# Idle TensorE products beside the first norm: three short ones for each long one

**Profiler page.** One profiled execution on the slowest core, in us unless ns is written; L12 is line 12 of the kernel. 1 busy time (PEld: TensorE's weight loads), 2 busy tenths in 40 slices (PEclk: granted clock), 3 DMA queues, 4 the chain that ended last, 5 costly groups with the idle time before them and its releaser, 6 DMA issues.

```text
span 281.4 us, 3677 instructions; the slowest of 8 cores (280.8 to 281.4 us)
## 1 busy us (share of the span) xinstructions
PE 271.9 (97%) x1209; PEld 222.9 (79%) x1209; DVE 206.8 (73%) x335; ACT 171.8 (61%) x214; POOL 161.8 (57%) x144
## 2 busy tenths in 40 slices
PE   7899999999999999999999999999999999999992
PEld 5677778888888888888888888888888887777892
DVE  2788798978869858985995898588755959684242
ACT  3568768877667767776775777565444897133001
POOL 7764497778847546763766567294344598331002
PEclk9999999999999999999999999999999999999997
DMA  6940400052014206113230601231002000000034
GB/s 178 304 161 2 112 1 2 3 131 38 19 47 86 56 1 132 13 47 82 53 56 2 130 1 23 49 83 6 15 1 19 1 21 0 0 0 3 0 149 151
DMA packets 15235, 15.35 MB, mean 55 GB/s; under 512 B 8048, under 2 KB 9328, under 8 KB 15216
## 3 DMA queue, kind: packets, MB, share of 16 engines
q1 hardware_dynamic: 14944, 14.85, 22.4%
q10 hardware_dynamic: 272, 0.26, 0.3%
HBM read 7.41 MB, written 2.13 MB: 34 GB/s over the span
## 4 chain that ended last, share of the span: by engine, by line
PE 91%; DVE 3%; DMA 2%; issue 1%; SPq 0%; DVEq 0%
PE ob L856 11%; PE st L830 10%; PE st L837 10%; PE ob L852 10%; PE ring L819 10%; PE ob L853 10%; PE ring L275 4%; PE ring L276 4%; PE ring L277 4%; DMA x<-x 2%; PE st L1149 1%; PE st L1156 1%; PE st L1150 1%; DVE nmax L1241 1%; PE st L275 1%; PE st L896 1%
## 5 line engine op out<-in xcount | busy, mean ns | idle before, releaser
L540 POOL TENSOR_TENSOR pl<-pf,ph 128x512 fp32r<-128x512 f32 x64 | 85.0, 1331 | 65.5 <-ACT ph L684 64.4
L1241 DVE TENSOR_REDUCE nmax<-ring 128x1 f32<-128x512 f32 x120 | 79.9, 682 | 18.6 <-PE ring L819 17.4
L684 ACT ACTIVATE ph<-st 128x1024 fp32r<-128x1024 f32 x64 | 65.7, 1026 | 34.3 <-PE ob L856 34.3
L681 ACT ACTIVATE pf<-st 128x1024 f32<-128x1024 f32 x64 | 65.8, 1028 | 19.1 <-PE st L837 12.8
L1164 DVE TENSOR_TENSOR pl<-pf,ph 128x512 fp32r<-128x512 f32 x64 | 68.5, 1072 | 1.9 <-ACT ph L684 1.0
L830 PE MATMUL st<-qa,ka 128*128 128x512 f32 x128 | 51.0, 399 | 0.0
L856 PE MATMUL ob<-pl,v 128*128 128x512 f32 x128 | 50.5, 395 | 0.5 <-DVE pl L1164 0.5
L837 PE MATMUL st<-qb,kb 65*128 65x512 f32 x128 | 50.9, 397 | 0.0
L852 PE MATMUL ob<-ph,v 128*128 128x512 f32 x128 | 50.6, 395 | 0.0
L853 PE MATMUL ob<-ph,v 128*128 128x512 f32 x128 | 50.2, 392 | 0.0
L819 PE MATMUL ring<-ka,qa 128*128 128x512 f32 x120 | 48.7, 409 | 0.6 <-DVE nmax L1241 0.6
(11 more groups left out here) (226 smaller groups left out, 376.1 us busy)
## 6 DMA issues: line engine op xcount, KB each, us to landing
qa<-qs SPq DMA_DIRECT2D x28, 128.0 KB, 4.0
qb<-qs SPq DMA_DIRECT2D x14, 128.0 KB, 3.7
rbc<-bounce SPq DMA_DIRECT2D x14, 128.0 KB, 5.0
out<-x SPq DMA_DIRECT2D x7, 256.0 KB, 2.3
x<-x SPq DMA_DIRECT2D x3, 512.0 KB, 7.6
wo_raw<-out_w SPq DMA_DIRECT2D x4, 256.0 KB, 5.4
wo_raw<-query_w SPq DMA_DIRECT2D x1, 768.0 KB, 11.0
core_raw<-core_w SPq DMA_DIRECT2D x1, 576.0 KB, 11.8
```

Source lines behind the costliest of these rows:

```text
L540: pool.tensor_tensor(pl[:, g % 2, cols], pf[:, g % 2, cols], ph[:, g % 2, cols].bitcast(F32), ALU.subtract).then_inc(low_pool, 1)
L681: act.activation(pf[:, g % 2, :], scores, ACT.Exp).then_inc(exp_full, 1)
L684: act.activation(ph[:, g % 2, :], scores, ACT.Exp).then_inc(exp_hi, 1)
L1241: dve.tensor_reduce(nmax2[:, t, j:j + 1], ring_bank(item), AX.X, ALU.max, negate=True).then_inc(max_read, 1)
```

**Old kernel.**

| what | us |
|---|---|
| median of 3 runs (lowest, highest) | 284.4 (283.94, 300.32) |
| span of the profiled execution, slowest core (all cores) | 281.4 (280.8 to 281.4) |
| TensorE busy in it | 271.9 (97%) |
| VectorE busy | 206.8 (73%) |
| ScalarE busy | 171.8 (61%) |
| GpSimd busy | 161.8 (57%) |

**Computes.**

```python
def _L0_conv_ref(x, query_proj, key_proj, value_proj, out_proj):
    rx = x.reshape(B, C, -1).transpose(0, 2, 1)
    q = jnp.einsum('bnd,hkd->bnhk', rx, query_proj)      # 8 heads of 64
    k = jnp.einsum('bmd,dk->bmk', rx, key_proj)          # one key for all heads
    attn = jax.nn.softmax(jnp.einsum('bnhk,bmk->bnhm', q, k), axis=-1)
    v = jnp.einsum('bmd,dv->bmv', rx, value_proj)
    o = jnp.einsum('bnhm,bmv->bnhv', attn, v)
    return jnp.einsum('bnhv,dhv->bnd', o, out_proj).reshape(s)
...
x = x + _L0_conv_ref(_gn(x), ...)
x = x + _L1_conv_ref(_gn(x), ...)    # a 3x3 convolution of rank 128, and a bias
```

**Change tried.** Each idle product of 512 columns beside the norm becomes three, of 130, 130 and 66 columns, with another block of the same tile of ones as weights and as moving data. The nine ahead of the norm stay as they were.

```diff
     WARM_FIRST, WARM_BESIDE_NORM = 9, (2, 6, 2, 2, 1, 1, 1)
+    SHORT_PRODUCTS = (P + 2, P + 2, KD + 2)
...
             def warm_beside_norm(n):
-                warm_up(WARM_BESIDE_NORM[n], st_bank[3])
+
+                for _ in range(WARM_BESIDE_NORM[n]):
+                    for cols in SHORT_PRODUCTS:
+                        pe.matmul(st_bank[3][:, 0:cols], v1[:, 1, :],
+                                  v1[:, 2:4, :].rearrange("p m n -> p (m n)")[:, 0:cols], start=True, stop=True)
```

**Estimate beforehand.** The prediction took TensorE, 97% busy, to bound the kernel, with the norm's chain on it from 9.3 us. Seven triples on that chain added 0.4 us, handed on to the end: 284.9 us, between 283.8 and 287.8 us.

**After the run.** The edit cost 1.9% of the run time.

| | before | after |
|---|---|---|
| median us (lowest, highest) | 284.17 (283.84, 300.32; 4 runs) | 289.28 (288.58, 290.63; 4 runs) |
| ratio | | 1.0194, 95% interval 1.0168 to 1.022 |
| profiled execution: its time, span of the slowest core | span 281.4 | 290.63, span 288.9 |
| spans of all cores in it | 280.8 to 281.4 | 284.6 to 288.9 |
| TensorE busy | 271.9 (97%) | 280.4 (97%) |

The change costs 1.9%, about 5 us. Every time is the slowest core's; the device time lies about 1.7 us above that core's span. Executions in the chip's slower state are left out of the ratios; 300.32 is one. The profiled execution after the change is the slowest of its four, 1.35 us above the median.

A forecast was written before the change was run, and what follows sets the result against it.

The forecast's parts named there:

- The first eight triples lie in the shadow of the load of x: Start of the norm: the first eight idle products hide behind the 6.85 us load, with about 0.9 us idle behind them.
- Each of the last seven costs 0.06 us more: Idle products on the norm's chain: three short ones take 0.29 us, 0.06 more than a long one; seven make +0.4 us.
- Nothing behind the norm changes: After the norm: work stays the same, and TensorE, 97% busy, hands the shift on to the end.
- The strongest way to slower: Over 2% slower, chance 0.05: short products at quarter column rate, and TensorE back at its first products' rate; 290.5 us.
- a quarter of the column rate: Short products beside the norm: 0.54 us a triple, 2.2 us over the last seven, 0.8 us by earlier ones overrunning.
- a fall of the clock for 3 us: Sparser work lets TensorE fall back to the rate of its first products for some 3 us of work.
- the overrun of the first eight triples: Within the slower case: at quarter rate the earlier triples overrun their gap behind the load of x, costing 0.8 us.
- The range: Whole kernel time: between 283.8 and 287.8 us, with chance 0.94 for within 2%.

**Why the prediction was wrong.**

The main cause: with three short products for each idle product of 512 columns, TensorE is at its lower level, 1.2 GHz, for 7 to 15 us of the norm, by core, and at that level the idle products themselves become the chain. On the slowest core it ran 512-column products every 0.43 us as late as 19 us, where the kernel before ran them every 0.23 us from about 6 us on, and eight triples took 5.12 us in front of the second tile's statistics. Neither the lower level nor the triples' length does it alone. With no idle products beside the norm the lower level lasted to about 16 us on the slowest core, and the kernel took only 0.8 us more than before. With triples only in the last seven of the fifteen places the clock had risen on most cores, and they cost 1.1 us. The whole change costs 5.1 us (284.17 to 289.28), and triples in the first eight places alone 4.5 us (284.27 to 288.78).

- **The first eight triples lie in the shadow of the load of x, so that only the last seven can move the end.** Wrong, and the step that failed. It took the durations of 512-column products at the full rate and left the triples at that rate. At the full rate it holds: with triples in these places alone, the three cores that ran at the upper level from 7 us on spanned 280.6 to 280.8 us, no more than before. But in the same execution four cores that had not risen and one that fell spanned 284.0 to 286.8 us, and this kernel's median was 288.78 us.
- **Each of the last seven costs 0.06 us more, 0.4 us in all.** The right mechanism (a weight load for every product, whatever its columns) with a size somewhat low: a triple takes 0.33 us at the full rate, not 0.29, against 0.23 us for a long one, 0.7 us in all. At half rate it takes 0.64 us. The 66-column product was put at 0.07 us by its columns; but the weight loads come evenly every 0.11 us, whatever the columns, so it too costs 0.11 us. That the 0.11 us of the four 128-column products it was read from came out right is partly luck: those have weights of 64 columns, not 128. These seven alone measured 1.1 us; part of it may come from three cores whose clock rose late and which spanned 282.8 to 283.6 us in the profile. By its own numbers the forecast would be 284.8 us (284.4 + 0.4), not 284.9.
- **Nothing behind the norm changes.** Right: from the fourth sum of statistics to the first scores the slowest core took 14.96 us after and 14.91 before, and the shift of 7.6 us came out at the end as 7.5 us.
- **The strongest way to slower**, given 0.05, was a quarter of the column rate together with a fall of the clock for 3 us. The quarter rate is not there: triples of 326 and of 512 columns take the same 0.33 to 0.34 us. The fall is there and is much longer: of the eight profiled cores four fell at about 8 to 9 us and were back at 16 to 22 us; four did not rise before 17 us. Its own prices would also have given 1.6 us for the overrun of the first eight triples (8 x 0.31 less the gap of 0.92), not 0.8. That a core might not rise in time at all was not considered. Nine products in 4.04 us ahead of the norm showed that TensorE starts at half rate, and in the trace before two of the eight cores rose only at 7 to 8 us, among the products under change.
- **The range** ended at 287.8 us. Its rows were of one core; the time is the slowest of eight. With triples widened to 512 columns, seven of eight profiled cores spanned 280.8 to 282.4 us (280.8 to 281.4 before), and the time was still 1.9% longer, in that execution by one core that missed the early rise.

The Trainium skill, "TensorE: Matmul & The Clock Gate", section "What's actually happening", states that the throttled rate is the default and that activity releases it. The traces agree: the cores profiled here begin with 512-column products 0.43 us apart, and the kernel before is at 0.23 us by 8 us.

What stays open: what exactly about the triples the clock answers to. With triples of 130, 130 and 66 columns in all places four of four risen cores fell, and with them in the first eight places one of four; with 172, 170 and 170 columns none of seven fell, but one core rose only at about 18 us; with pairs of 256 all eight rose and stayed. That is what the profiled executions show, one of each kernel; a rule between these is not shown. Nor is there a trace of a core that kept the clock with the whole change, though two of its 32 spans, 281.0 and 281.4 us, are no longer than before.

**What to carry to other kernels.**

The form of an idle product that is to keep TensorE's clock up matters, and is worth a run of its own: here splitting each in two of 256 columns cost 0.15%, splitting it in three 1.9% (with 326 columns in all and with 512), and leaving it out 0.4%. Such filler stands in the engine's line, so price it at half rate as well, and ask what happens on a core whose clock is late: the slowest of eight sets the time. In the profile, take the level from the spacing of equal products, core by core; a mean granted clock of 0.997 hid 21 us at half rate.

**What the runs showed of the hardware.**

- Weight loads of 128 x 128 fp32r, each with a product behind it, came evenly every 0.11 us at the upper level and every 0.21 us at the lower (a triple in 0.33 and in 0.64 us), whether the products had 66, 130 or 172 columns. The Trainium skill, "TensorE: Matmul & The Clock Gate", section "LDWEIGHTS (loading the stationary operand)", gives the ns of a load as its columns divided by 1.2, which for 128 columns makes 107 ns, an estimate from that page. The interval at the upper level agrees, 0.11 us; at the lower level it measured about twice as much.
- On a core of the changed kernel the granted clock fell to half at about 9.3 us, in the middle of an unbroken row of 24 short products, with the profile showing TensorE busy (2.00 of 2.00 us).
- The granted clock of a stretch reads 1.00 ahead of a core's first recorded rise, though products come at half rate there: on the slowest core of the changed kernel 512-column products came every 0.43 us at 16 us.
- The moment of the first rise differs by core and by run. By the spacing of the products it lay between about 5 and 8 us in the kernel before; there the late cores lost nothing by it, as their second sum of statistics began at 9.7 to 9.9 us like the others' (9.7 to 10.1). With the same products up to 9 us and triples only in the last seven places, three cores rose only at 10 to 11 us.
